# A two-layer cross-attention kernel: another order of the opening, and a last tile with its own order and buffers

### What does this kernel compute?

```python
def _L0_xattn_ref(x, inp, ...):          # x (8, 1024, 512), inp = ctx (8, 64, 512), 16 heads of 32
    q, k, v = x @ Wq + bq, inp @ Wk + bk, inp @ Wv + bv
    attn = softmax(q k^T / sqrt(32))                # per head
    x = x + (attn v) @ Wo + bo
    return x + gelu(x @ W1 + b1) @ W2 + b2          # W1 512 x 2048
def _L1_xattn_ref(queries=x, keys=ctx, values=ctx, ...):
    Q = relu(queries @ Wq.T + bq); K = relu(keys @ Wk.T + bk); V = relu(values @ Wv.T + bv)
    scores = Q K^T / sqrt(32)                       # per head
    scores = NEG where sum(keys, -1) == 0, and where key index > query index
    attn = softmax(scores) * (sum(queries, -1) != 0)
    out = attn V + queries
    return gamma * (out - mean) / (std + 1e-8) + beta   # std with ddof=1
```

### What was edited?

The opening loads the context and the first key weights in halves and works each half as it lands; the bias goes ahead of wq0; the other small loads, the stores of keys and values, wk1, wv1 and w1 have new places in the DMA queue. The row sums of the context (for the key mask) come after group 5 and are made of the high and low parts in fp32r instead of the raw fp32. The low part of w1 is made half by VectorE, behind the low parts of the attention output, and half by GpSimd. w2's first quarters are loaded in one DMA each. The last period leaves the common body: each engine gets a `closing()`, tile 31's chunks 1 and 3 put their scores in `mlp`, chunks 2 and 3 their probabilities in `probs_late`, its output goes to `out_last`, the layer norm is two fused VectorE operations for each block of 128 rows, and each block has its own store. The layer norm of tile 30 stays on ScalarE and GpSimd.

```diff
+
+        def closes(a):
+            return a.fixed and a.n == 2 * NT - 1
+
+        def probs_of(a, c):
+            return probs_late[:, c % 2] if closes(a) and c >= 2 else probs[:, c % 2]
+
+        def scores_of(a, c):
+            if closes(a) and c % 2:
+                return mlp[:].rearrange("p a (b k) -> p (a b) k", k=HC * S)
+            return scores[:]
...
             def opening():
-                sp.dma_start(ctx_raw[:], io["ctxT"].rearrange("(c p) n -> p c n", p=P)).then_inc(ctx_loaded, 16)
-                load_raw("wk0", 0)
+                for h in range(2):
+                    cs = slice(2 * h, 2 * h + 2)
+                    sp.dma_start(ctx_raw[:, cs], io["ctxT"].rearrange("(c p) n -> p c n", p=P)[:, cs]).then_inc(ctx_loaded[h], 16)
+                    sp.dma_start(raw[0][:, cs], io["wk0"].rearrange("(c p) n -> p c n", p=P)[:, cs]).then_inc(wk0_loaded[h], 16)
                 sp.dma_start(x_in[:], x0_dram[:, :, columns(0)]).then_inc(x0_loaded, 16)
+                sp.dma_start(persist["bias"][:], io["bias"]).then_inc(bias_loaded, 16)
                 load_raw("wq0", 1)
-                sp.dma_start(persist["bias"][:], io["bias"]).then_inc(small_loaded, 16)
-                sp.dma_start(bv[:], io["bv"]).then_inc(small_loaded, 16)
-                sp.dma_start(ident[:], io["ident"]).then_inc(small_loaded, 16)
-                sp.dma_start(tri[:], io["tri"]).then_inc(small_loaded, 16)
-                sp.wait_ge(kvw_lo_made, 1)
+                sp.wait_ge(kvw_lo_made, 2)
                 load_raw("wv0", 0)
+                sp.dma_start(bv[:], io["bv"]).then_inc(bv_loaded, 16)
...
                 sp.wait_ge(qo_lo_made, 1)
                 load_raw("wo0", 1)
-                sp.dma_start(x_res[:, 0], x0_dram[:, :, columns(0)]).then_inc(res_loaded[0], 16)
-                for g in range(4):
+                sp.dma_start(ident[:], io["ident"]).then_inc(ident_loaded, 16)
+                for g in range(1, 4):
...
+                sp.wait_ge(kvw_lo_made, 3)
+                load_raw("wk1", 0)
                 sp.wait_ge(kv_zeroed, 1)
...
                 load_k(0, 0)
-                sp.wait_ge(kvw_lo_made, 2)
-                load_raw("wk1", 0)
                 sp.wait_ge(qo_lo_made, 2)
                 load_raw("wv1", 1)
+                load_w1(0)
                 store_kv(4)
+                store_kv(5)
                 sp.wait_ge(kv_stored[0], 96)
                 load_v(0, 0)
+                sp.wait_ge(x_lo_made, 4)
+                sp.dma_start(x_in[:], x0_dram[:, :, columns(1)]).then_inc(x_loaded, 16)
+                sp.dma_start(x_res[:, 0], x0_dram[:, :, columns(0)]).then_inc(res_loaded[0], 16)
+                sp.dma_start(tri[:], io["tri"]).then_inc(tri_loaded, 16)
...
-                load_w1(0)
-                for g in range(6, 10):
+                for g in range(8, 10):
                     store_kv(g)
...
             over_periods(sp, body)
-            store_out(2 * NT - 1)
-            sp.wait_ge(out_stored, 16 * NT)
+            store_out(2 * NT - 2)
+            for b in range(QB):
+                sp.wait_ge(final_made, b + 1)
+                sp.dma_start(out_dram[NT - 1][:, b], out_last[:, b]).then_inc(out_stored, 16)
+            sp.wait_ge(out_stored, 16 * (NT + 3))
...
                 normalise(a, 3)
-                for g in range(11, 14):
-                    low_kv(g)
+                low_kv(11)
+                low_kv(12)
+                pool.wait_ge(kv_ready, 12)
+                pool.wait_ge(w1_hi_made, 2)
+                pool.tensor_tensor(w1[0][1][:, 4:8], w1_raw[0][:, 4:8], w1[0][0][:, 4:8], ALU.subtract).then_inc(w1_lo_made, 1)
+                low_kv(13)
...
-            root(2 * NT - 1)
-            for b in range(QB):
-                affine(2 * NT - 1, b)
+
+            def closing():
+                a = tile_of(2 * NT - 1)
+                root(a.n - 1)
+                low_queries(a, 0)
+                low_queries(a, 1)
+                low_queries(a, 2)
+                normalise(a, 0)
+                low_queries(a, 3)
+                normalise(a, 1)
+                normalise(a, 2)
+                normalise(a, 3)
+                for b in range(QB):
+                    affine(a.n - 1, b)
+                root(a.n)
+
+            closing()
...
             def opening():
                 a = tile_of(0)
-                act.wait_ge(ctx_loaded, 16)
-                act.activation(ctx_hi[:], ctx_raw[:], ACT.Copy).then_inc(ctx_hi_made, 1)
-                high_kv_weight(0)
+                for h in range(2):
+                    cs = slice(2 * h, 2 * h + 2)
+                    act.wait_ge(ctx_loaded[h], 16)
+                    act.activation(ctx_hi[:, cs], ctx_raw[:, cs], ACT.Copy).then_inc(ctx_hi_made, 1)
+                    act.wait_ge(wk0_loaded[h], 16)
+                    act.activation(kvw_hi[0][:, cs], raw[0][:, cs], ACT.Copy).then_inc(kvw_hi_made, 1)
                 split_x(0)
+                act.wait_ge(bias_loaded, 16)
+                high_keys(0)
                 act.wait_ge(raw_loaded[1], 16)
                 act.activation(wq0[0][:], raw[1][:], ACT.Copy).then_inc(qo_hi_made, 1)
-                act.wait_ge(small_loaded, 64)
-                high_keys(0)
+                high_keys(1)
                 high_kv_weight(1)
-                high_keys(1)
                 high_keys(2)
+                high_keys(3)
                 act.wait_ge(raw_loaded[1], 32)
                 act.activation(wo[0][:], raw[1][:], ACT.Copy).then_inc(qo_hi_made, 1)
...
                 rectify(9)
                 high_kv(9, kv_masked, 2)
                 exps(a, 3)
+                act.wait_ge(kvw_lo_made, 5)
+                act.wait_ge(w1_loaded, 16 * JH)
...
                 high_probs(a, 3)
-                act.wait_ge(kvw_lo_made, 4)
-                act.wait_ge(w1_loaded, 16 * JH)
...
+            def closing():
+                a = tile_of(2 * NT - 1)
+                queries(True, a, 0)
+                queries(True, a, 1)
+                exps(a, 0)
+                queries(True, a, 2)
+                exps(a, 1)
+                queries(True, a, 3)
+                exps(a, 2)
+                high_probs(a, 0)
+                exps(a, 3)
+                high_probs(a, 1)
+                for b in range(QB):
+                    standardise(a.n - 1, b)
+                high_probs(a, 2)
+                high_probs(a, 3)
+                for b in range(QB):
+                    act.wait_ge(o_ready, 4 * (NT - 1) + b + 1)
+                    act.activation(out_last[:, b], acc[:, b % 2], ACT.Copy).then_inc(out_copied, 1)
+
+            closing()
...
+                low_keys(0)
                 dve.wait_ge(qo_hi_made, 1)
                 dve.tensor_tensor(wq0[1][:], raw[1][:], wq0[0][:], ALU.subtract).then_inc(qo_lo_made, 1)
-                dve.wait_ge(ctx_lo_made, 1)
-                dve.wait_ge(rows_summed, 1)
-                dve.tensor_scalar(kv_keep[:], turned[:, 0], 0.0, None, ALU.not_equal).then_inc(kv_kept, 1)
-                dve.wait_ge(kv_kept, 1)
-                dve.tensor_scalar(neg_row[:], kv_keep[0:1, :], -NEG, NEG, ALU.mult, ALU.add).then_inc(neg_made, 1)
-                dve.wait_ge(small_loaded, 64)
-                low_keys(0)
...
                 low_keys(1)
+                dve.wait_ge(kvw_hi_made, 3)
+                dve.tensor_tensor(kvw_lo[1][:], raw[0][:], kvw_hi[1][:], ALU.subtract).then_inc(kvw_lo_made, 1)
                 low_keys(2)
                 low_keys(3)
                 low_queries(a, 0)
                 low_queries(a, 1)
+                dve.wait_ge(bv_loaded, 16)
                 sum_values(4)
                 sum_values(5)
                 shift(False, a, 0)
...
+                dve.tensor_scalar(kv_keep[:], turned[:, 0], 0.0, None, ALU.not_equal).then_inc(kv_kept, 1)
                 sum_values(6)
                 invert(False, a, 0)
                 shift(False, a, 1)
...
                 values(False, a, 2)
                 values(False, a, 3)
+                dve.wait_ge(kv_ready, 12)
+                dve.wait_ge(w1_hi_made, 1)
+                dve.tensor_tensor(w1[0][1][:, 0:4], w1_raw[0][:, 0:4], w1[0][0][:, 0:4], ALU.subtract).then_inc(w1_lo_made, 1)
                 for c in range(C):
                     add_attention(a, c)
...
+            def closing():
+                a = tile_of(2 * NT - 1)
+                layer_stats(a.n - 1)
+                layer_scale(a.n - 1)
+                keep_queries(a)
+                shift(True, a, 0)
+                shift(True, a, 1)
+                invert(True, a, 0)
+                shift(True, a, 2)
+                invert(True, a, 1)
+                low_probs(a, 0)
+                shift(True, a, 3)
+                invert(True, a, 2)
+                low_probs(a, 1)
+                values(True, a, 0)
+                invert(True, a, 3)
+                values(True, a, 1)
+                low_probs(a, 2)
+                low_probs(a, 3)
```

(121 more changed lines are left out.)

65 lines of the change are left out of this document (37 added, 28 removed).

### Where does the old version spend its time?

One profiled execution on the slowest core, in us unless ns is written; L12 is line 12 of the kernel. 1 busy time (PEld: TensorE's weight loads), 2 busy tenths in 40 slices (PEclk: granted clock), 3 DMA queues, 4 the chain that ended last, 5 costly groups with the idle time before them and its releaser, 6 DMA issues.

```text
span 2637.9 us, 33931 instructions
## 1 busy us (share of the span) xinstructions
PE 2546.4 (97%) x12488; PEld 2132.3 (81%) x12488; DVE 1359.1 (52%) x1923; ACT 1078.7 (41%) x1571; POOL 872.4 (33%) x601
## 2 busy tenths in 40 slices
PE   7899999999999999999999999999999999999995
PEld 5688888888888888888888888888888888888874
DVE  3565444554445554455532656555556555555564
ACT  3444333343333433333433444444444444444433
POOL 4412212122222122221212344543444445444445
PEclk8899999999999999999999999999999999999998
DMA  5422221122220222211242121111212111121200
GB/s 201 153 88 80 81 88 39 50 80 85 84 76 14 80 85 84 81 33 55 69 164 88 48 68 44 46 52 64 72 64 72 48 50 53 48 72 64 72 17 32
DMA packets 149706, 187.32 MB, mean 71 GB/s; under 512 B 56929, under 2 KB 65377, under 8 KB 149602
## 3 DMA queue, kind: packets, MB, share of 16 engines
q1 hardware_dynamic: 149602, 185.78, 21.9%
HBM read 110.25 MB, written 75.50 MB: 70 GB/s over the span
## 4 chain that ended last, share of the span: by engine, by line
PE 82%; DVE 5%; issue 4%; POOL 3%; ACT 3%; DMA 1%; SPq 1%; POOLq 0%; DVEq 0%; ACTq 0%
PE mlp L1085 27%; PE mlp L1107 20%; PE acc L1132 11%; PE acc L1220 7%; PE acc L1204 6%; PE turned L1187 3%; PE scores L1169 2%; DVE probs L802 2%; DVE row_max L800 2%; PE scores L1173 2%; PE scores L1171 2%; POOL q_lo L391 1%; PE scores L1165 1%; PE acc L1233 1%; POOL probs L382 1%
## 5 line engine op out<-in xcount | busy, mean ns | idle before, releaser
L764 DVE TENSOR_TENSOR g_lo<-g_full,g_hi 128x512 fp32r<-128x512 f32 x256 | 209.2, 817 | 564.6 <-ACT g_hi L578 564.5
L382 POOL TENSOR_TENSOR probs<-probs,row_inv 128x1024 f32<-128x1024 f32 x128 | 244.5, 1910 | 641.4 <-DVE row_inv L823 539.6
L572 ACT ACTIVATE g_full<-mlp,bias 128x512 f32<-128x512 f32 x256 | 176.3, 689 | 422.9 <-PE mlp L1085 422.8
L538 ACT ACTIVATE probs<-probs 128x1024 f32<-128x1024 f32 x128 | 135.5, 1058 | 334.5 <-DVE probs L802 334.5
L778 DVE TENSOR_TENSOR x_res<-mlp,x_res 128x512 f32<-128x512 f32 x192 | 132.3, 689 | 255.1 <-PE mlp L1107 254.6
L387 POOL TENSOR_TENSOR h_lo<-x_res,h_hi 128x512 fp32r<-128x512 f32 x64 | 82.5, 1289 | 425.0 <-ACT h_hi L564 425.0
L395 POOL TENSOR_TENSOR xo_lo<-x_res,xo_hi 128x512 fp32r<-128x512 f32 x64 | 82.7, 1292 | 389.0 <-ACT xo_hi L586 389.0
L1132 PE MATMUL acc<-xo_hi,wq_hi 128*128 128x512 f32 x512 | 202.3, 395 | 2.9 <-POOL xo_lo L395 2.9
L1085 PE MATMUL mlp<-h_hi,w1b_hi 128*128 128x512 f32 x512 | 203.5, 398 | 0.0
L1107 PE MATMUL mlp<-g_hi,w2b_hi 128*128 128x512 f32 x512 | 202.4, 395 | 0.3
L1132 PE MATMUL acc<-xo_lo,wq_hi 128*128 128x512 f32 x512 | 202.1, 395 | 0.0
(11 more groups left out here) (137 smaller groups left out, 5922.5 us busy)
## 6 DMA issues: line engine op xcount, KB each, us to landing
x_in<-in_xT SPq DMA_DIRECT2D x16, 1024.0 KB, 7.1
x_res<-in_xT SPq DMA_DIRECT2D x16, 1024.0 KB, 12.8
x_hi_scratch<-h_hi SPq DMA_DIRECT2D x16, 1024.0 KB, 9.7
x_lo_scratch<-h_lo SPq DMA_DIRECT2D x16, 1024.0 KB, 11.6
y_scratch<-x_res SPq DMA_DIRECT2D x16, 1024.0 KB, 4.7
h_hi<-x_hi_scratch SPq DMA_DIRECT2D x16, 1024.0 KB, 5.8
h_lo<-x_lo_scratch SPq DMA_DIRECT2D x16, 1024.0 KB, 8.4
x_res<-y_scratch SPq DMA_DIRECT2D x16, 1024.0 KB, 5.5
```

Source lines behind the costliest of these rows:

```text
L382: pool.tensor_tensor(p3, p3, row_inv[:, c % 2].unsqueeze(2).to_broadcast([P, HEADS, S]), ALU.mult).then_inc(probs_ready, 1)
L538: act.activation(probs[:, c % 2], probs[:, c % 2], ACT.Exp, scale=SCALE).then_inc(exp_made, 1)
L572: act.activation(g_full[:, j % 2], mlp[:, j % 2], ACT.Gelu_apprx_tanh, bias=b1[:, JH * second + j:JH * second + j + 1]).then_inc(gelu_made, 1)
L764: dve.tensor_tensor(g_lo[:, j % 4], g_full[:, j % 2], g_hi[:, j % 4], ALU.subtract).then_inc(g_lo_made, 1)
```

### How fast was the old version?

| | before |
|---|---|
| median of 3 runs | 2640.06 us |
| the profiled execution, its own time | 2639.67 us |
| its span | 2637.9 us |
| TensorE busy, of the span | 2546.4 us (97%) |
| VectorE / ScalarE / GpSimd busy | 1359.1 (52%) / 1078.7 (41%) / 872.4 (33%) us |
| TensorE busy in 0 to 120 us | 90.2 us |
| TensorE busy in 2560 to 2640 us | 44.0 us |
| granted TensorE clock, mean | 0.989 |

### What did the forecast say?

TensorE was taken to bound the long middle, untouched by the change, so time could be won only at the ends: 2640 minus 14 us at the opening and 13 at the closing gives 2613 us, range 2602 to 2625.

### Did it help?

Change in run time: -1.1%.

The kernel after takes 2611.55 us (median of 4 runs, 2609.57 to 2612.21), the kernel before beside it 2639.66 us: a ratio of 0.9887, 95% interval 0.9872 to 0.9903, or 28.1 us less. The profiled execution took 2610.9 us, its span is 2609.1 us.

A forecast was written before the change was run, and what follows sets the result against it.

The forecast's parts named there:

- The closing's larger term: Closing, behind the last root: GpSimd's eight passes and whole store, 17.6 us, become fused VectorE passes and block stores, 9 us; wins 9.
- The last tile's order: Closing: scores and VectorE's max and shift stop sharing one buffer, queries made early; last row_max perhaps 4 us earlier.
- The opening's sum: Opening, from TensorE's waits and start: 5 + 4 + 5 + 2 - 2 = 14 us less.
- row sums away from the front, matmuls earlier: Opening: halved loads and no row sums ahead start key matmuls some 5 us earlier; later row sums cost 2 us.
- first key groups read out ahead of the weight splits: Opening: waits for kv_lo, 5.9 us, come from small loads and VectorE's earlier weight splits; the new order takes away 4 us.
- w1's split in its new place: Ahead of the output projection: the 5.3 us xo_lo wait is VectorE's w1 split; half to GpSimd, half later, 5 us go.
- smaller waits: Opening: smaller waits of TensorE may give 2 us more.
- The step on TensorE's start: Opening: TensorE idles to 6.32 us, then spends 6.31 us on row sums; first key matmuls would come some 5 us earlier.
- The way to the other side: A later wait swallows the opening's gain, and tile 30's affine on GpSimd delays the end by 10 us: about 2650 us.

### Why was the prediction right, and where its steps were not?

The forecast was 2613 us, in 2602 to 2625, as 2640 minus 14 us at the opening and 13 us at the closing. The kernel took 2611.55 us. With the opening's change alone it took 2627.13 us and with the closing's alone 2625.01, beside 2640.07 before: 12.9 and 15.1 us, which add up to the whole. The largest single cause is the layer norm of the last tile: with it alone put back to ScalarE's and GpSimd's passes and one store of 1 MB, the kernel took 2621.56 us, 10.0 more.

**The closing's larger term was right in mechanism and in size.** The prediction read that behind the last root GpSimd ran eight passes of 1.3 us in line and a 1 MB store followed, 17.6 us, and put 9 us in its place. After, the first four passes start on VectorE at 2600.85 us, beside the root at 2600.93, and the span ends at 2609.1, 8.2 us behind the root's start: a gain of 9.4 for the 9 forecast. From the last addition of values to the end the stretch went from 23.0 to 13.6 us, which is the same 9.4. Some 2 us of it are the stores by blocks: from the last pass to the end it took 4.8 us before and 2.5 after.

**The last tile's order was forecast at 4 us, and brought 3.3, from two misses that nearly cancel.** From VectorE's last MLP addition to the last addition of values, the trace shows 48.8 us before and 43.6 after. Not all of these 5.3 us are order: the 24 query matmuls with which the last tile starts took 8.6 us before and 5.7 after, in the same order and behind the same wait of 2.9 us, at a lower and a higher granted clock. With the closing changed alone they took 8.5 us, and the stretch was 45.5 us. So the order is worth 3.3 us, and of the clock's 2.9 us some 2 arrive at the end of the stretch. The prediction took its 4 us from VectorE's last row maximum of the scores, 36.1 us behind the mark before. With the closing alone it is 29.6 us behind it, 6.5 us nearer and not 4; but from it to the last addition of values the chain grew from 12.7 to 15.9 us, a loss that the sum had put at nothing. There the chain after goes three times through a turn on TensorE, a high part on ScalarE and low parts of the probabilities on VectorE, 1.3 us for each pair.

**The opening's sum was right by luck, for its terms were not.** It was put together from waits of TensorE, each taken for a gain if its reason went. Undone one at a time in the kernel after, which took 2611.55 us and reached the first matmul with w1, where the periods begin, at 114.48 us:

| part | forecast | median with it undone | first w1 matmul |
|---|---|---|---|
| row sums away from the front, matmuls earlier | 5 - 2 | 2611.28 | 113.07 |
| first key groups read out ahead of the weight splits | 4 | 2612.98 | 115.47 |
| w1's split in its new place | 5 | 2610.64 | 111.02 |
| wk1's load ahead of the reload of the keys | not named | 2613.89 | 116.84 |
| smaller waits | 2 | not tried | |

Three profiles with the same opening have the first w1 matmul at 113.70, 114.48 and 115.64 us, and the medians are uncertain by a few microseconds, so in the first two rows no gain or loss can be told from nothing. The one part whose worth is clear of the noise is the last but one: in the kernel before, moving the load of wk1 alone ahead of the reload of the keys took 2635.64 us instead of 2640.2, 4.6 us less, with a first w1 matmul 4.0 us earlier. It took away a wait of 4.1 us ahead of the first turn, which the prediction did not name.

The step that failed is "the wait of 5.3 us for xo_lo, the low part of the attention output, is the split of w1 on VectorE, so 5 us go". The two conversions that ScalarE makes of w1 had to stand somewhere as well, and their new place, between the exponentials and the high parts of the probabilities, lengthened the wait for the low part of the turned probabilities from 2.8 to 4.7 us, while 2.8 of the 5.3 us stayed: 8.1 us of waits before, 7.5 after, 6.7 with the old place in the new opening. GpSimd also takes 4.61 us for the half that VectorE does in 2.28. The Trainium skill, "GPSIMD Engine Reference", section 3.1, gives 1.96 as the ratio of the two engines for an fp32 tensor_tensor of 2048 elements for each partition; the trace agrees, with 2.0.

The step on TensorE's start failed likewise. Starting 5.5 us earlier is no gain if a later wait does not move with it: with the row sums put back, the matmuls started 2.3 us later and the wait ahead of the first score was 1.8 us longer, and nothing was lost. The 4 us for the key groups were really gained there, for with the old read-out the first query matmul came 4.1 us later; but the wait ahead of the first score, 3.9 us, shrank to 0.3 and took them up. What did move was the line of other engines: the last keys are stored 7.7 us earlier, so their reload, the first score (46.4 to 41.2 us) and wk1 (issued at 44.0, then 30.3 us) come earlier, and GpSimd's first normalise with them (59.7 to 49.4).

What stays open is which parts make up the 12.9 us together. By the marks TensorE is 5.2 us ahead at the first score, 7.9 at the first turn (61.8 to 53.9 us), 11.0 at the last turn of that tile (96.6 to 85.6) and 13.4 at its output projection (110.0 to 96.6), while no single step back cost more than 2.4 us. The parts cover for one another, as the wait ahead of the first score shows, so single steps back cannot add up to the whole. No two parts were undone together, and the halved loads and the later small loads, which every one of these kernels kept, were not tried apart.

**The way to the other side** did not open. For it the prediction named a later wait that would swallow the opening's gain, and 10 us of delay by the layer norm of tile 30, which now stands on GpSimd ahead of the last root: about 2650 us. The first w1 matmul came 13.8 us earlier and without a wait ahead of it. The last of tile 30's eight passes and the root on GpSimd, after:

```profile
2597.33 1.28 POOL L440 TENSOR_TENSOR out_sb<-out_sb,gb 128x512 f32<-128x512 f32 x1
2600.93 1.45 POOL L433 TENSOR_TENSOR ln<-ln,half 128x4 f32<-128x4 f32 x1 [2.32 <-DVE ln L947]
```

The eight passes ran from 2588.21 to 2598.61 us, in a gap in which GpSimd had nothing else, and the last root waited another 2.3 us for VectorE's variance: that much it had to spare.

### What carries over to other kernels?

At the end of a kernel no later work hides a pass: there, move the last elementwise work to the faster engine, fuse it, start what doesn't need the last statistic beside it, and store by blocks. What this wins can be read off the chain before the change; here 9 us were forecast and 9.4 measured. At the start, a wait of the busiest engine is not yet a gain: ask for each which later wait stays where it is, and follow the line of loads, splits and low parts on the other engines. Here a load that stood behind a wait and eight small issues in the DMA queue cost 4.6 us, and 6.3 us of matmuls in front cost nothing that could be measured. After such a change, undo its parts one by one; one of those here, the new place of w1's split, brought nothing at all and may have lost some.

### What did the runs show of the hardware that was not expected?

The first query matmuls of the last tile, before and after, on the timeline of TensorE:

```profile
2568.88 0.77 PE L1132 MATMUL acc<-xo_hi,wq_hi 128*128 128x512 f32 x1 [2.88 <-POOL xo_lo L395]
2569.44 0.63 PE L1132 MATMUL acc<-xo_lo,wq_hi 128*128 128x512 f32 x1
2569.87 0.63 PE L1132 MATMUL acc<-xo_hi,wq_lo 128*128 128x512 f32 x1
```

```profile
2554.79 0.47 PE L1245 MATMUL acc<-xo_hi,wq_hi 128*128 128x512 f32 x1 [2.88 <-POOL xo_lo L420]
2555.10 0.40 PE L1245 MATMUL acc<-xo_lo,wq_hi 128*128 128x512 f32 x1
2555.33 0.39 PE L1245 MATMUL acc<-xo_hi,wq_lo 128*128 128x512 f32 x1
```

The same work came behind the same idle time of 2.88 us; once the matmuls start every 0.43 us (the 1.2 GHz level, 512 columns), once every 0.23 (2.4 GHz). Over eleven profiles, one each of this kernel and its variants, the 24 matmuls took 5.70, 5.72, 7.08, 7.30, 7.31, 7.33, 7.33, 8.50, 8.54, 8.57 and 8.62 us, behind 2.88 us of idle time in every one. The 5.70 and the 8.57 us come from two kernels that differ only in what follows these matmuls, so such a stretch can move by 2.9 us with no change of the program ahead of it. The Trainium skill, "TensorE: Matmul & The Clock Gate", section "What's actually happening", says that the window of activity the chip looks at runs freely and does not start with the kernel, so that the number of slow matmuls varies from run to run; the eleven numbers agree with that. They don't prove it: no kernel was profiled twice, and the three kernels with the old opening all lie at 8.50 to 8.62 us.

The row sums in front had a side that the count of waits misses. With them there, the second key matmul took 0.40 us; without them, in the kernel after, 0.63, and the key matmuls went on at the lower clock to 17.3 us. Behind 6.5 us of plain fp32 work the clock was up from the start, and with the row sums in front the four key groups ended no later (the first query matmul came at 23.81 us, without them at 24.32).
